# Channel maxima begin right behind the second layer's maxima, one by one amid scores, sums, output tiles and attend steps

## The chip, the core and the metric

The kernel runs on one core of a Trainium2 chip. The metric is the device time of one execution in microseconds (us), from its start to its end; less is better. Before the change three executions took 709.99, 711.8 and 715.89 us, with a median of 711.8 us.

## What is computed

Two cross-attention layers run one after the other on `x`, 4 batches of 1024 positions with 320 features. The context has 64 rows of 192 features per batch.

```python
# layer 0: 20 heads of 16 features, all 64 context rows are keys
q, k, v = x @ Wq, ctx @ Wk, ctx @ Wv
x = softmax(q k^T / 4) v @ Wo + bo + x
# layer 1: 8 heads of 40 features, 60 rows are keys, the last 4 rows (ca) are tokens
hs     = mha(x @ Wq, enc @ Wk, enc @ Wv)
ca_q1  = einsum('btc,th->bch', ca, Wq_ca)      # one query per context channel: 192 of them
ca_hs1 = mha(ca_q1[:, indices], x, x)          # keys and values are the 1024 positions
ca_hs2 = mha(ca_hs1 @ Wq, ca @ Wk_ca, ca @ Wv_ca)
out    = (hs + ca_hs2) @ Wout + b_out + x
```

The channel path (`ca_q1`, `ca_hs1`) has 8 heads x 192 channels = 1536 queries per batch against 1024 keys. Its softmax needs the largest score of each query before any exponent is taken. These are the channel maxima. The outputs are float32 and everything is kept near float32 precision by splitting operands into a high and a low part.

## The kernel before

Features lie on the partitions and positions on the free axis. A batch has two halves (`s` = 0, 1) of 512 positions. Every engine (SP, GpSimd, ScalarE, VectorE, TensorE) runs its own program, and all five programs walk the same hand-written lists of steps: `START`, then `STEADY` in a loop of three turns, then `LAST` (function `run`, L438). A step is a name with indices, and each engine does what it has under that name and skips what it has not. So the lists set, by hand, the order of the work on each in-order engine. In `STEADY` the number behind the name is 0 for batch b and 1 for batch b+1. The stretch that matters here joins the end of layer 1, half 1, of batch b with the start of layer 0, half 0, of batch b+1:

- `maxima1` (TensorE L1325, VectorE L1027): scores of 128 queries, reduced to maxima per head. `shift1` (L1335, ScalarE L779) transposes the maxima into a row operand. `scores1` has four banks of 4, 7, 4 and 4 matmuls, and ScalarE takes the exponent of each bank (L786). `sums1` (TensorE L1362) adds the exponents up. `reciprocals1` is VectorE L1033, `rec_split1` ScalarE L734 and VectorE L978. `values1` is ten matmuls in plain float32 into three banks, copied out by ScalarE L791. `normalize1`, `split_o1` and `output1` follow (three output tiles of nine matmuls, added to the residual by VectorE L1052).
- `project0`, `maxima0`, `shift0` and `attend0` do the same for layer 0. `project0` (ScalarE L699, VectorE L946) also makes SP copy the queries into a stacked operand `QS` (L507), 30 transfers a half. A quarter of `maxima0` takes two 512-column banks, and every second quarter one more bank (VectorE L955 and L963). `shift0` (TensorE L1224, ScalarE L711) lets SP spread the maxima by three transfers (L512). `attend0` has parts 0 to 6: part 0 is score banks 0 to 3, parts 1 to 3 two score banks each, part 4 the sums (L1265, 80 small matmuls), parts 5 and 6 the values.
- `channel_maxima` part m (0 to 11) is two matmuls of 512 columns, each into a bank of its own (`products`, L1181, operands `GS` and `CAS`), and two VectorE reductions (L1059). `GS` is filled by three SP transfers (L548) after `project1`. `channel_shift` (L1064, L1387) follows part 11.

PSUM has eight banks. Layer 0 goes round a ring `R0` of three, layer 1 and the channel path round a ring `R1` of three others, in the order of the lists, and two banks hold sums. TensorE may write a bank only after the use before it in the ring has been read out.

The lines that one channel part comes down to:

```python
def channel_maxima(b, part):            # TensorE
    pe.wait_ge(gs_here, b * 96 + 96 + 1)
    pe.wait_ge(blocks1_ready, b * 7 + 7)
    for m in tiles_of_part(part):       # one tile
        for s in range(2):
            products(R1, b, ("cmax", m, s), P, [(CAS[...], GS[0:3 * HT, half(s)])])
```

Of the kernel before, what the change touches and what calls it, by code (L numbers as in the profile page):

```python
# [171 lines left out]
def names_of(steps):  # L172

    for name in ring1_order(steps):
        if name[0] == "fin":
            yield from ((*name, t) for t in range(3))
        else:
# [27 lines left out]
          ("project1", 0, 1, 1), ("split0", 1, 0), ("blocks0", 1), ("project1", 0, 1, 2), ("naturals", 0, 1, 0),  # L205
          ("naturals", 0, 1, 1), ("naturals", 0, 1, 2), ("naturals", 0, 1, 3), ("maxima1", 0, 1, 0), ("load_x", 1, 1),
# [7 lines left out]
          ("channel_maxima", 0, 5), ("channel_maxima", 0, 6), ("channel_maxima", 0, 7), ("attend0", 1, 0, 2),  # L214
          ("channel_maxima", 0, 8), ("channel_maxima", 0, 9), ("attend0", 1, 0, 3), ("channel_maxima", 0, 10),
          ("channel_maxima", 0, 11), ("split0", 1, 1), ("attend0", 1, 0, 4), ("channel_shift", 0),
          ("reciprocals0", 1, 0), ("attend0", 1, 0, 5), ("rec_split0", 1, 0), ("attend0", 1, 0, 6), ("normalize0", 1, 0),
          ("channel_values", 0, 0), ("split_o0", 1, 0), ("channel_values", 0, 1), ("channel_values", 0, 2), ("output0", 1, 0, 0),
# [1396 lines left out]
```

## Time and profile before

| what | value |
|---|---|
| three executions | 709.99, 711.8, 715.89 us; median 711.8 us |
| profiled execution | 718.69 us, its span 717.0 us |
| granted TensorE clock, mean | 0.942 of full speed |
| TensorE busy | 631.1 us, 88% of the span, 3670 matmuls |
| VectorE busy | 361.9 us, 50% |
| ScalarE busy | 294.1 us, 41% |
| GpSimd busy | 91.2 us, 13% |

The span runs from the first to the last instruction. A busy TensorE is not one at its peak, because matmuls are pipelined: the modelled length of a 512-column matmul is longer than its distance to the next one, and a matmul that waits for its bank can be drawn long. The clock of the page is what the throttle granted, where 1.0 is 2.4 GHz and 0.5 is 1.2 GHz. The chain of waits follows the work that ended last back through what released it.

### The profile page before, as it was taken

The page shows a single profiled execution, that of the slowest core. Times are in us where ns is not written, and L with a number is a line of the kernel's source. Part 1 is how long each engine was busy: PE and PEld are TensorE (multiplying, and loading weights), DVE is VectorE, ACT ScalarE, POOL GpSimd, SP SyncE. Part 2 cuts the span into 40 slices and gives each one's busy share as a digit, 9 for nine tenths or more (in the row PEclk, how much of TensorE's full clock was granted, in tenths as well). Part 3 has the DMA queues.
Part 4 walks back from the last instruction along what each step waited for, and adds up shares of the span by engine and source line. Part 5 has one row for each costly group of instructions (what it writes and reads, how often), then busy time and mean ns, then how long its engine had stood idle before and what let it go on. Part 6 is the DMA issues. An engine that isn't in the chain of part 4 may idle for free.

```text
span 717.0 us, 10647 instructions
## 1 busy us (share of the span) xinstructions
PE 631.1 (88%) x3670; PEld 421.9 (59%) x3670; DVE 361.9 (50%) x657; ACT 294.1 (41%) x587; POOL 91.2 (13%) x78
## 2 busy tenths in 40 slices
PE   4898879899999898989999888989999888899795
PEld 2765656675557565665557555666547556565462
DVE  4556351756763436446663446446573446366503
ACT  2324235443354354532454445442454444433171
POOL 4241400040020003040020003032020003000000
PEclk9979888999999989999979989999999989999996
DMA  8946450025101341015100342014100331000002
GB/s 262 269 103 208 114 126 1 1 51 143 21 2 27 87 135 57 15 30 141 31 1 14 98 119 75 0 42 133 43 1 8 99 113 40 1 12 1 0 1 73
DMA packets 35278, 48.41 MB, mean 68 GB/s; under 512 B 13139, under 2 KB 17667, under 8 KB 35232
## 3 DMA queue, kind: packets, MB, share of 16 engines
q1 hardware_dynamic: 33024, 41.72, 21.5%
q0 software_dynamic: 1248, 4.72, 2.2%
q10 hardware_dynamic: 960, 1.31, 0.8%
q8 instruction: 35, 0.57, 0.4%
q14 instruction: 11, 0.09, 0.0%
HBM read 17.85 MB, written 9.60 MB: 38 GB/s over the span
## 4 chain that ended last, share of the span: by engine, by line
PE 64%; DVE 15%; ACT 7%; issue 7%; DMA 3%; ACTq 1%; SPq 1%; POOL 1%; DVEq 0%; POOLq 0%
PE bank L1181 45%; PE bank L1397 6%; DVE cmax L1059 4%; PE bank L1265 3%; DVE nmax L955 3%; PE bank L1125 2%; ACT recH L734 2%; DVE nmax L1027 1%; DMA X_sb<-in_xT 1%; ACTq L704 1%; PE bank L1224 1%; PE bank L1312 1%; DMA QS<-nmaxT 1%; PE bank L1441 1%; PE bank L1325 1%
## 5 line engine op out<-in xcount | busy, mean ns | idle before, releaser
L815 ACT ACTIVATE PO<-bank 128x384 f32<-128x384 f32 x128 | 54.1, 500 | 35.1 <-PE bank L1181 34.7
L726 ACT ACTIVATE loaded_P<-bank 128x512 f32<-128x512 f32 x80 | 43.0, 599 | 53.8 <-PE bank L1181 53.5
L1059 DVE TENSOR_REDUCE cmax<-bank 128x1 f32<-128x512 f32 x96 | 59.7, 678 | 7.9 <-PE bank L1181 7.7
L955 DVE TENSOR_REDUCE nmax<-bank 128x8 f32<-128x512 f32 x64 | 40.6, 682 | 28.7 <-PE bank L1181 28.6
L642 POOL TENSOR_TENSOR XL<-X_sb,XH 128x1024 fp32r<-128x1024 f32 x8 | 18.9, 2357 | 261.0 <-ACT XH L692 261.0
L1397 PE MATMUL bank<-PO,X1N_sb 128*64 128x192 f32 x512 | 52.0, 335 | 0.0
L1181 PE MATMUL bank<-GS_sb,CAS_sb 96*128 96x512 f32 x96 | 43.0, 488 | 7.0 <-DVE cmax L1059 3.7
L1397 PEld LDWEIGHTS bank<-PO,X1N_sb 128*64 128x64 f32 x512 | 32.6, 136 | 14.3 <-issue 9.4
L1007 DVE SCALAR_TENSOR_TENSOR X_sb<-bank,bo_sb,X_sb 128x512 f32<-128x512 f32 x24 | 18.0, 750 | 45.3 <-PE bank L1181 45.2
L1181 PE MATMUL bank<-CAS_sb,GS_sb 97*128 97x384 f32 x128 | 36.6, 375 | 2.2 <-ACT PO L815 1.8
L1019 DVE TENSOR_TENSOR q1L<-bank,q1H 128x512 fp32r<-128x512 f32 x24 | 16.6, 691 | 41.5 <-ACT q1H L767 41.5
L1181 PE MATMUL bank<-QS,KS_sb 116*128 116x512 f32 x80 | 31.3, 469 | 6.5 <-ACT loaded_P L726 4.0
L699 ACT CAST q0H<-bank 128x512 fp32r<-128x512 f32 x24 | 14.1, 586 | 55.5 <-PE bank L1181 46.7
L1181 PEld LDWEIGHTS bank<-GS_sb,CAS_sb 96*128 96x128 f32 x96 | 19.1, 200 | 29.7 <-DVE cmax L1059 11.9
L1181 PE MATMUL bank<-PO,V_sb 128*128 128x512 f32 x80 | 36.4, 601 | 0.0
L734 ACT ACTIVATE recH<-rec,group_rows 128x128 fp32r<-128x128 f32 x64 | 20.4, 391 | 37.5 <-DVE rec L1033 36.4
L1181 PE MATMUL bank<-KB0H_sb,q0H 128*128 128x512 f32 x64 | 25.9, 472 | 9.6 <-ACT q0H L699 6.0
L786 ACT ACTIVATE PO<-bank 128x512 f32<-128x512 f32 x32 | 19.2, 599 | 35.0 <-PE bank L1181 34.9
L596 POOL TENSOR_TENSOR KB1H_sb<-KT,mKB_sb 128x256 fp32r<-128x256 f32 (+1 forms) x12 | 6.7, 558 | 197.6 <-DMA VW_sb<-scratch_VW 189.1
L1181 PEld LDWEIGHTS bank<-CAS_sb,GS_sb 97*128 97x128 f32 x128 | 22.1, 188 | 15.6 <-ACT PO L815 7.7
L767 ACT CAST q1H<-bank 128x512 fp32r<-128x512 f32 x24 | 14.2, 590 | 40.7 <-PE bank L1181 40.7
L978 DVE SCALAR_TENSOR_TENSOR recL<-rec,group_rows,recH 128x128 fp32r<-128x128 f32 x64 | 24.6, 436 | 11.6 <-ACT recH L734 11.6
(172 smaller groups left out, 1303.2 us busy)
## 6 DMA issues: line engine op xcount, KB each, us to landing
QS<-q0H SPq DMA_DIRECT2D x156, 64.0 KB, 2.0
X_sb<-in_xT POOLq DMA_DIRECT2D x6, 768.0 KB, 6.1
QS<-q0L SPq DMA_DIRECT2D x64, 64.0 KB, 2.0
out_T<-x1T SPq DMA_DIRECT2D x8, 512.0 KB, 3.0
X_sb<-in_xT SPq DMA_DIRECT2D x2, 768.0 KB, 9.1
QS<-q0H ACTq DMA_DIRECT2D x20, 64.0 KB, 4.9
QS<-nmaxT SPq DMA_DIRECT2D x8, 160.0 KB
scratch_V<-early_V SPq DMA_DIRECT2D x1, 1280.0 KB, 6.8
```

What stands on the lines that cost most here:

```text
L642: nc.gpsimd.tensor_tensor(XL[:], X[:, 0:2, half(s)], XH[:, 0:2].bitcast(F32), ALU.subtract)\
L726: R0.read(nc.scalar.activation(P0[:, i], R0.bank("sT", s, i)[:], ACT.Exp, scale=SCALE0), "sT", s, i)
L734: nc.scalar.activation(recH[:, c], rec[:], ACT.Copy, scale=group_rows[:, c:c + 1]).then_inc(rec_hi, 1)
L786: R1.read(nc.scalar.activation(P1[:, p], R1.bank("sT", s, p)[:], ACT.Exp, scale=SCALE1), "sT", s, p)
L815: R1.read(nc.scalar.activation(PCA[:, n % CSLOTS], R1.bank("csT", p, kt)[:, 0:PC], ACT.Exp, scale=SCALE1), "csT", p, kt)
L955: R0.read(nc.vector.tensor_reduce(nmax0[:, qt, 8 * t:8 * t + 8], R0.bank("max", s, qt, t)[:].rearrange("p (h k) -> p h k", k=NK), axis=AX. ...
L978: nc.vector.scalar_tensor_tensor(recL[:, c], rec[:], group_rows[:, c:c + 1], recH[:, c].bitcast(F32), ALU.mult, ALU.subtract).then_inc(rec ...
L1007: R0.read(nc.vector.scalar_tensor_tensor(x, R0.bank("wo", s, t)[:], bo0[:, t:t + 1], x, ALU.add, ALU.add), "wo", s, t)
L1059: R1.read(nc.vector.tensor_reduce(cmax2[:, m, s:s + 1], R1.bank("cmax", m, s)[:], axis=AX.X, op=ALU.max), "cmax", m, s)
L1181: last = nc.tensor.matmul(ring.bank(*name)[0:rows, 0:cols], lhsT, rhs, start=(i == 0), stop=(i == len(parts) - 1))
L1265: last = nc.tensor.matmul(sums0[32 * c:32 * c + 32, 0:P], OH0[:, p], P0[:, p, P * c:P * c + P], start=(p == 0), stop=(p == PAIRS0 - 1))
L1397: last = nc.tensor.matmul(sums1[64 * i:64 * i + 64, 0:C], X1N[:, kt, head:head + 64], PCA[:, n % CSLOTS, C * i:C * i + C], start=(kt == 0) ...
```

## The change

Only the order of steps in `STEADY` changes. The channel maxima, which stood from behind `maxima0` quarter 2 on and mostly after `output1`, now start right behind the last quarter of `maxima1`. Three parts come by the end of the first two pairs of score banks, one amid `maxima0`, and the rest one by one or in pairs between later steps. `sums1` and `reciprocals1` move ahead of quarter 2 of `maxima0`, `rec_split1` ahead of quarter 3. The last output tile now stands behind part 1 of `attend0`. No instruction is added or removed. `START` and `LAST` stay.

```diff
-          ("maxima1", 0, 1, 3), ("project0", 1, 0, 2), ("shift1", 0, 1), ("scores1", 0, 1, 0), ("scores1", 0, 1, 1),
-          ("scores1", 0, 1, 2), ("scores1", 0, 1, 3), ("maxima0", 1, 0, 0), ("maxima0", 1, 0, 1),
-          ("maxima0", 1, 0, 2), ("channel_maxima", 0, 0), ("maxima0", 1, 0, 3), ("channel_maxima", 0, 1),
-          ("sums1", 0, 1), ("reciprocals1", 0, 1), ("rec_split1", 0, 1), ("values1", 0, 1), ("channel_maxima", 0, 2), ("shift0", 1, 0), ("normalize1", 0, 1),
-          ("split_o1", 0, 1), ("channel_maxima", 0, 3), ("attend0", 1, 0, 0), ("output1", 0, 1, 0),
-          ("output1", 0, 1, 1), ("output1", 0, 1, 2), ("channel_maxima", 0, 4), ("attend0", 1, 0, 1),
-          ("channel_maxima", 0, 5), ("channel_maxima", 0, 6), ("channel_maxima", 0, 7), ("attend0", 1, 0, 2),
-          ("channel_maxima", 0, 8), ("channel_maxima", 0, 9), ("attend0", 1, 0, 3), ("channel_maxima", 0, 10),
+          ("maxima1", 0, 1, 3), ("channel_maxima", 0, 0), ("project0", 1, 0, 2), ("shift1", 0, 1), ("channel_maxima", 0, 1),
+          ("scores1", 0, 1, 0), ("scores1", 0, 1, 1), ("channel_maxima", 0, 2),
+          ("scores1", 0, 1, 2), ("scores1", 0, 1, 3), ("maxima0", 1, 0, 0), ("channel_maxima", 0, 3), ("maxima0", 1, 0, 1),
+          ("sums1", 0, 1), ("reciprocals1", 0, 1), ("maxima0", 1, 0, 2), ("rec_split1", 0, 1), ("maxima0", 1, 0, 3),
+          ("values1", 0, 1), ("channel_maxima", 0, 4), ("shift0", 1, 0), ("normalize1", 0, 1),
+          ("split_o1", 0, 1), ("channel_maxima", 0, 5), ("attend0", 1, 0, 0), ("output1", 0, 1, 0), ("channel_maxima", 0, 6),
+          ("output1", 0, 1, 1), ("channel_maxima", 0, 7), ("attend0", 1, 0, 1), ("output1", 0, 1, 2), ("channel_maxima", 0, 8),
+          ("attend0", 1, 0, 2), ("channel_maxima", 0, 9), ("channel_maxima", 0, 10), ("attend0", 1, 0, 3),
           ("channel_maxima", 0, 11), ("split0", 1, 1), ("attend0", 1, 0, 4), ("channel_shift", 0),
```

## Rows read from the trace of the kernel before

**Rows 1.** The page: busy time by engine; the chain that ended last, by engine and line.
```profile
PE 631.1 (88%) x3670; PEld 421.9 (59%) x3670; DVE 361.9 (50%) x657; ACT 294.1 (41%) x587; POOL 91.2 (13%) x78
PE 64%; DVE 15%; ACT 7%; issue 7%; DMA 3%; ACTq 1%; SPq 1%; POOL 1%; DVEq 0%; POOLq 0%
PE bank L1181 45%; PE bank L1397 6%; DVE cmax L1059 4%; PE bank L1265 3%; DVE nmax L955 3%; PE bank L1125 2%; ACT recH L734 2%; DVE nmax L1027 1%; DMA X_sb<-in_xT 1%; ACTq L704 1%; PE bank L1224 1%; PE bank L1312 1%; DMA QS<-nmaxT 1%; PE bank L1441 1%; PE bank L1325 1%
```
**Rows 2.** Timeline of VectorE, first turn: start us, length us, line, operation, count, idle before.
```profile
161.68 0.70 DVE L946 TENSOR_TENSOR q0H<-bank,q0H 64x512 fp32r<-64x512 f32 x1 [0.94 <-ACT q0H L699]
167.11 2.48 DVE L955 TENSOR_REDUCE nmax<-bank 128x8 f32<-128x512 f32 x4 [4.73 <-PE bank L1181]
...
175.49 0.94 DVE L1033 RECIPROCAL rec<-bank 128x128 f32<-128x128 f32 x1
...
192.31 9.64 DVE L1059 TENSOR_REDUCE cmax<-bank 128x1 f32<-128x512 f32 x16
```
**Rows 3.** Timeline of TensorE, first turn, from the scores of layer 1 to layer 0's sums.
```profile
162.17 0.50 PE L1181 MATMUL bank<-q1H,KB1H_sb 128*128 128x512 f32 x1 [0.70 <-ACT nmaxT L779]
...
166.68 0.86 PE L1181 MATMUL bank<-KB0H_sb,q0H 128*128 128x512 f32 x3
167.86 0.50 PE L1181 MATMUL bank<-KB0H_sb,q0H 128*128 128x512 f32 x1 [0.32 <-DVE nmax L955]
...
173.47 4.56 PE L1181 MATMUL bank<-PO,V_sb 128*128 128x512 f32 x10
178.35 0.98 PE L1181 MATMUL bank<-GS_sb,CAS_sb 96*128 96x512 f32 x2 [0.31 <-ACT PO L791]
179.25 1.05 PE L1224 MATMUL bank<-ident_sb,nmax 128*20 128x128 f32 x8
...
185.17 0.86 PE L1181 MATMUL bank<-q1H,W2H 128*128 128x512 f32 x3
...
187.26 0.86 PE L1181 MATMUL bank<-q1H,W2H 128*128 128x512 f32 x3
...
200.76 3.87 PE L1265 MATMUL bank<-loaded_P,OH_sb 128*32 128x128 f32 x80
```
**Rows 4.** Timeline of ScalarE, first turn.
```profile
163.46 0.60 ACT L786 ACTIVATE PO<-bank 128x512 f32<-128x512 f32 x1 [1.34 <-PE bank L1181]
...
177.73 1.53 ACT L791 COPY PO<-bank 128x512 f32<-128x512 f32 x3
```
**Rows 5.** Timeline of SP's queue, first turn: GS, the last QS transfers, the spread maxima.
```profile
154.35 0.59 SPq L548 DMA_DIRECT2D GS_sb<-q1H  x1
...
173.11 4.39 SPq L507 DMA_DIRECT2D QS<-q0H  x7
180.94 2.55 SPq L512 DMA_DIRECT2D QS<-nmaxT  x3
```
**Rows 6.** Transfers into GS by their source line, time to landing.
```profile
DMA to landing us min/median/max: 1.9/2.0/2.5
```
**Rows 7.** Timeline of TensorE in LAST, where parts already lie amid scores.
```profile
647.21 0.63 PE L1181 MATMUL bank<-GS_sb,CAS_sb 96*128 96x512 f32 x2
648.12 0.50 PE L1181 MATMUL bank<-q1H,KB1H_sb 128*128 128x512 f32 x1 [0.28 <-ACT PO L786]
```
**Rows 8.** Timeline of TensorE: layer 0's sums in the second and third turn.
```profile
364.28 4.03 PE L1265 MATMUL bank<-loaded_P,OH_sb 128*32 128x128 f32 x80
528.12 2.39 PE L1265 MATMUL bank<-loaded_P,OH_sb 128*32 128x128 f32 x80
```
**Rows 9.** Stretches: us, PE, PEld, DVE, ACT, POOL busy (count), PEclk, DMA share, GB/s.
```profile
167.00:172.50 5.50, 4.76 (x20) 2.29 (x20) 5.39 (x9) 0.47 (x1) 0.00 (x0) 1.00 0.49 124
358.00:361.00 3.00, 3.00 (x7) 1.96 (x8) 2.63 (x5) 1.08 (x2) 0.00 (x0) 0.50 0.00 0
508.70:511.10 2.40, 1.58 (x5) 0.78 (x5) 2.40 (x5) 2.38 (x5) 0.00 (x0) 0.99 0.53 112
511.10:515.00 3.90, 3.90 (x12) 3.02 (x11) 0.93 (x3) 0.72 (x2) 0.00 (x0) 0.57 0.10 20
```

## The prediction

> **What bounds the kernel now.** I began with the page. TensorE is busy 88% of the span and holds 64% of the chain that ended last. VectorE holds 15% of it, of which the channel maxima are 4% and layer 0's maxima 3% [rows 1]. So time can come only from places where TensorE's in-order program stands behind VectorE. The timelines show where. VectorE ends layer 0's last query split at 162.38 and then sits idle for 4.73 us, while TensorE runs the scores of layer 1. From 167.11 it has more than it can do, and from 192.31 it reduces sixteen channel banks in a row in 9.64 us, 0.60 us each [rows 2]. TensorE makes such a bank in 0.23 us: an output tile of nine matmuls takes 187.26 - 185.17 = 2.09 us. From 185.17 to the sums of layer 0 at 200.76 it has 27 + 6 + 16 = 49 matmuls of 512 columns, which is 11.4 us of work in 15.59 us [rows 3]. That is 4.2 us a turn spent behind the reductions. The pattern occurs in all three turns of the loop. The change moves no work out of the kernel. It can only put reductions into VectorE's idle 4.73 us and take them from the end.
>
> **The walk.** I follow the first turn in its own times with these distances. Matmul to matmul is 0.23 us. From the start of a bank's last matmul to the start of its reader it is 0.43 us on VectorE (166.68 to 167.11) and 0.49 on ScalarE (the fourth score matmul, at 162.97, to 163.46). A reduction comes every 0.60 us, and its bank is free 0.75 us after its start: the fourth matmul of the maxima, which takes the first one's bank again, starts at 167.86, that long after 167.11 [rows 2 to 4].
>
> *Scores of layer 1.* Part 0 now stands ahead of layer 0's last projection and costs TensorE 0.47 us. GS is there: its last transfer is issued at 154.35 and lands 2.0 us later [rows 5, 6], at 156.4, and part 0's place is at about 158.95 (162.17 less the wait of 0.70, four transposes of 0.6 in all and eight matmuls of 1.9). The moved query split delays only the last six of SP's 30 QS transfers, which SP reaches long afterwards, because it issues without a gap until 177.5 [rows 5]. Part 1 rides in the 0.70 us in which TensorE waits for the transposed maxima [rows 3]: free. Part 2 behind the second score bank costs 0.47 us, and the third score bank then waits: the second's seventh matmul starts at 165.07, its exponent runs from 165.56 to 166.16 (0.60 us [rows 4]), and part 2 is out at 165.77, so some 0.45 us. In LAST, where a part already lies between two score banks, the next score bank waits 0.28 us for the same release [rows 7]. Layer 0's first maxima start at 166.68 + 0.47 + 0.47 + 0.46 = 168.08. Term **+1.40**, with three parts done.
>
> *Layer 0's maxima.* Today they take 166.68 to 173.47 = 6.79 us up to the values, with parts 0 and 1 and the sums [rows 3]. New order on VectorE: two maxima from 168.51, two channel reductions, three maxima, then the reciprocal at 172.71 (0.94 us, as at 175.49 [rows 2]), two maxima from 173.6. TensorE's second bank of quarter 3 needs the bank whose reduction starts at 173.6, so it starts at 174.35; the third needs the next, 174.95. The values start at 175.25, which is 7.17 us behind 168.08: the sums come early, but then TensorE stands behind the reciprocal. Term **+0.38**. This is new: today the reciprocal and two channel reductions lie under the values, where nothing waits for them.
>
> *Values to shift.* Today 173.47 to 179.25 = 5.78 us, because ScalarE copies the values only behind the split of the reciprocals (from 177.73), and part 2 waits for it [rows 3, 4]. In the new order the reciprocals are split by 175.1, so ScalarE keeps pace. Ten float32 matmuls (about 4.3 us of the 4.56 shown) and part 4 with one wait for the second copy give 4.85 us. Term **-0.93**. The shift of layer 0 starts at 180.10, so 0.85 us late.
>
> *Shift to output.* 185.17 - 179.25 = 5.92 us, set by SP's three transfers of the spread maxima, which start 1.7 us behind the shift [rows 3, 5]. One part lies in it before and after. QS's stream is over by then either way. Term **0**. Output starts at 186.02.
>
> *Output to sums.* 27 + 6 matmuls and six parts instead of eight: 45 matmuls, 10.5 us. Four waits remain. The second and third output tile share the bank of the one before them, and VectorE's 0.75 us addition is waited for: 0.5 us, then 0.1. Parts 8 to 11 still have only three banks and two score banks between them: 1.5 us. The sums start at 198.6, 12.6 us behind 186.02 instead of 15.59. Term **-3.0**.
>
> Sum: 1.40 + 0.38 - 0.93 + 0 - 3.0 = **-2.15 us a turn**, so -6.5 us in three turns. Everything behind the sums hangs on them in the same order (shift of the channels, reciprocals, the second half): the shift of the channel maxima, layer 0's reciprocals and values, then its second half. No queue's transfers start there that don't wait for these same steps, so I see nothing that takes the gain back. `START` and `LAST` are as before. Bounds for the terms: the first is at least 0.47 (part 0 alone has no cover) and at most 1.9; the second lies between -1 (if the early sums help) and +1.5; the last between -4.2, the whole loss of today, and -1.5. With the third term as it is, that is -5.7 to +1 us a turn, the ends hardly all at once.
>
> **The clock.** It falls to 1.2 GHz for some us inside this stretch, differently in each turn. In the second turn 358 to 361 stands at 0.50, behind the run of reductions. In the third, 511.1 to 515 stands at 0.57, behind the wait for the spread maxima, in which TensorE was busy 1.58 of 2.40 us [rows 9]. Layer 0's sums took 3.87 and 4.03 us in the first two turns and 2.39 in the third [rows 3, 8]. So falls cost the first turn 1.5 us, the second 1.6 + 1.0 (its stretch of reductions is that much longer), the third about 1.4: 5.5 us in all. On the other side, the new order leaves TensorE thin right ahead of the values: between 171.15 and 175.25 it has five matmuls, 1.2 us of work in 4.1. Today's stretch 167 to 172.5 is not so thin and kept 1.00 [rows 9]. I take falls as even, before against after, and put the rest into the rivals.
>
> The Trainium skill's page "TensorE: Matmul & The Clock Gate", section "HAM oscillation — how this bites in real kernels", says that a kernel which cycles through PSUM banks with short idles between groups of matmuls swings between the two clock levels. The trace agrees in the second turn and disagrees in the third, where the same run of reductions kept 1.00. By that rule a gap spread over more places is no gain: it speaks for the first rival below.
>
> **The basis.** The profiled execution took 718.69 us for a span of 717.0, which is 6.9 us above the median of the three timed ones (711.8). On the profile's own time the forecast is 712.2, on the median 705.3 us.
>
> **The rivals.**
> - *The clock falls ahead of the values, for a short while (0.25).* For: the 4.1 us with 1.2 us of work. Against: from 167 to 172.5, where TensorE stands behind VectorE today, the clock kept 1.00 [rows 9]. A fall as long as the third turn's costs about 1.9 us in the dense values, in every turn 5.7, and the gain is gone: 711 us.
> - *The falls behind the reductions go, and no new ones come (0.20).* For: the run of reductions, which a fall follows in two turns, shrinks from sixteen banks to eight with score banks between. Against: the wait for the spread maxima stays. Of the 5.5 us up to 4 are saved: 701 us.
> - *Slower (0.10).* Place: the values. The fall lasts as in the second turn, and values, part 4, shift and reciprocal products (4.3 + 0.5 + 0.5 + 1.4 us of full-speed work) all run at half speed: +6.7 - 2.15 = +4.5 us a turn, about 725 if in all three, 719 if in half of them. It decides against the change once more than 2.15 us of full-speed work a turn lies in the new fall.
> - *The gap isn't filled (0.10).* Score banks and parts share `R1`, and if TensorE waits for VectorE at each score bank, the 1.40 becomes 3.5: 711.8. Against: by the walk part 1's first bank is free at 163.51, when the second score bank wants it at 163.67.
>
> **How the numbers follow.** The forecast as walked has 0.35 and a range of its own of 702 to 709 us. 1% is 7.1 us, about what a measurement tells from no change, and the forecast lies just inside it. Faster by over 1% (under 704.7): 0.35 x 0.45 + nearly all of the second rival + a little = 0.37. Slower by over 1% (over 718.9): most of the slower rival, and a little from the others = 0.11. The rest, 0.52, is within. The range 699 to 714 takes in the falls gone at the low end and the short falls with 2 us of scatter at the high one.
>
> **What would show it.** In the changed kernel: channel reductions in VectorE's 4.73 us gap, three parts of them; layer 0's first maxima 5.4 us behind the first score matmul of layer 1 (4.5 today), the values 7.2 us behind these (6.8), the shift 4.85 behind the values (5.8), output 5.9 behind the shift (5.9), and layer 0's sums 12.6 behind output (15.6). The forecast is wrong if values run at a clock of 0.5, if TensorE waits for VectorE at the second or third score bank for over 0.5 us, or if the stretch from output to sums still takes over 14 us.

## The result and the profile after

| kernel | median us | runs | ratio to before, 95% interval |
|---|---|---|---|
| before | 712.33 (709.99 to 715.89) | 9 | |
| changed | 707.82 (705.66 to 711.42) | 9 | 0.9944 [0.9917, 0.9971] |

The change makes the kernel 4.5 us faster, 0.6%. The ratio is a comparison of its own and not exactly the quotient of the two medians. Two later sets gave 0.9952 [0.9926, 0.9979] and 0.9971 [0.9937, 1.0006]; the last interval just takes in no change. The forecast was 705.3 us, 6.5 below the median then shown, with a range of 699 to 714. The profiled execution took 707.82 us, with a span of 705.8 and a mean granted clock of 0.952. It is 10.9 us below that of before, more than twice what the medians differ by. Part of that is the clock, as shown below.

The chain of the page: work on VectorE's channel maxima is down from 4% to 2%.

```profile
PE 67%; DVE 13%; issue 7%; ACT 6%; DMA 3%; ACTq 2%; SPq 1%; POOL 1%; DVEq 0%; POOLq 0%
PE bank L1181 48%; PE bank L1397 6%; PE bank L1265 3%; DVE nmax L955 3%; PE bank L1125 2%; ACTq L704 2%; DVE cmax L1059 2%; DVE nmax L1027 1%; DMA X_sb<-in_xT 1%; PE bank L1224 1%; DMA QS<-nmaxT 1%; PE bank L1312 1%; ACT PO L786 1%; DVE recL L978 1%; PE bank L1441 1%
```

VectorE's timeline in the first turn, to be held against [rows 2]:

```profile
160.44 1.28 DVE L1059 TENSOR_REDUCE cmax<-bank 128x1 f32<-128x512 f32 x2
161.94 0.69 DVE L946 TENSOR_TENSOR q0H<-bank,q0H 64x512 fp32r<-64x512 f32 x1 [0.22 <-ACT q0H L699]
162.66 1.29 DVE L1059 TENSOR_REDUCE cmax<-bank 128x1 f32<-128x512 f32 x2
165.58 1.29 DVE L1059 TENSOR_REDUCE cmax<-bank 128x1 f32<-128x512 f32 x2 [1.63 <-PE bank L1181]
168.37 1.29 DVE L955 TENSOR_REDUCE nmax<-bank 128x8 f32<-128x512 f32 x2 [1.50 <-PE bank L1181]
...
172.56 0.94 DVE L1033 RECIPROCAL rec<-bank 128x128 f32<-128x128 f32 x1
...
195.06 4.86 DVE L1059 TENSOR_REDUCE cmax<-bank 128x1 f32<-128x512 f32 x8
```

The stretch that was 4.73 us of idle time holds two parts (162.66 and 165.58), a third stands just ahead of it (160.44), and the run at the end is eight banks instead of sixteen. TensorE's timeline in the first turn, against [rows 3]:

```profile
158.45 0.45 PE L1325 MATMUL bank<-KB1H_sb,q1H 128*128 128x192 f32 x3
158.73 0.68 PE L1181 MATMUL bank<-GS_sb,CAS_sb 96*128 96x512 f32 x2
...
162.51 0.47 PE L1181 MATMUL bank<-q1H,KB1H_sb 128*128 128x512 f32 x1 [0.24 <-ACT nmaxT L779]
...
165.99 0.50 PE L1181 MATMUL bank<-q1H,KB1H_sb 128*128 128x512 f32 x1 [0.22 <-ACT PO L786]
...
167.93 0.63 PE L1181 MATMUL bank<-KB0H_sb,q0H 128*128 128x512 f32 x2
...
170.20 1.08 PE L1362 MATMUL bank<-PO,OH_sb 128*32 128x128 f32 x32
171.50 1.69 PE L1181 MATMUL bank<-KB0H_sb,q0H 128*128 128x512 f32 x3 [0.22 <-DVE nmax L955]
174.11 0.51 PE L1181 MATMUL bank<-KB0H_sb,q0H 128*128 128x512 f32 x1 [0.92 <-DVE nmax L955]
174.70 0.50 PE L1214 MATMUL bank<-KB0H_sb,q0H 128*128 128x256 f32 x2
175.04 4.45 PE L1181 MATMUL bank<-PO,V_sb 128*128 128x512 f32 x10
...
179.89 1.05 PE L1224 MATMUL bank<-ident_sb,nmax 128*20 128x128 f32 x8
...
185.74 0.88 PE L1181 MATMUL bank<-q1H,W2H 128*128 128x512 f32 x3
...
188.86 0.96 PE L1181 MATMUL bank<-q1H,W2H 128*128 128x512 f32 x3 [0.37 <-DVE x1T L1052]
...
198.61 2.39 PE L1265 MATMUL bank<-loaded_P,OH_sb 128*32 128x128 f32 x80
```

Between 171.50 and 174.70 TensorE has four matmuls and stands behind VectorE. The next table reads the distances of both traces in the first turn, in us. Each is counted from start to start. Its first row compares the way from the last scores of `maxima1` (L1325) to the first score matmul of layer 1: 3.50 before, 4.06 after.

| from, to | before | after | measured | forecast |
|---|---|---|---|---|
| `maxima1` to first score, with part 0 between | 3.50 | 4.06 | +0.56 | +0.47 |
| first score to layer 0's maxima | 4.51 | 5.42 | +0.91 | +0.93 |
| maxima to values | 6.79 | 7.11 | +0.32 | +0.38 |
| values to shift | 5.78 | 4.85 | -0.93 | -0.93 |
| shift to output | 5.92 | 5.85 | -0.07 | 0 |
| output to sums | 15.59 | 12.87 | -2.72 | -3.0 |
| sum | | | -1.93 | -2.15 |

In three turns that is 5.8 us. The clock adds to it in this pair of profiles. Before, it fell to 1.2 GHz at the end of the reductions in two turns, and layer 0's sums took 3.87 and 4.03 us. Now they take 2.39 in all three turns. But the second turn shows something new: the values take 6.15 us where they took 4.56 in every turn of before.

```profile
333.17 6.15 PE L1181 MATMUL bank<-PO,V_sb 128*128 128x512 f32 x10
```

Its windows (us, PE, PEld, DVE, ACT, POOL busy with counts, clock, DMA share, GB/s), the first two in the first turn, the third in the second:

```profile
171.00:173.50 2.50, 1.77 (x15) 0.57 (x6) 2.50 (x5) 0.00 (x0) 0.00 (x0) 1.00 0.40 102
173.50:175.00 1.50, 0.81 (x3) 0.49 (x4) 1.47 (x5) 1.28 (x4) 0.00 (x0) 1.00 0.40 100
...
333.20:336.80 3.60, 3.60 (x7) 1.50 (x6) 2.54 (x6) 0.39 (x1) 0.00 (x0) 0.55 0.41 101
```

The third window is in the second turn's values, and the granted clock there is 0.55. This is the first rival's mechanism, in one turn of three in this profile.

### The profile page after: what moved, and what is told of

Read it like the earlier page. It is cut to its first block, busy times and chain, and to the rows that moved or that the text cites. A ratio compares the mean times of both kernels' runs of the same rounds, so it can differ in the third digit from the quotient of the medians.

```text
span 705.8 us, 10650 instructions
## 1 busy us (share of the span) xinstructions
PE 620.1 (88%) x3670; PEld 416.2 (59%) x3670; DVE 363.7 (52%) x657; ACT 294.8 (42%) x587; POOL 91.5 (13%) x78
## 3 DMA queue, kind: packets, MB, share of 16 engines
q10 hardware_dynamic: 960, 1.31, 0.8%
## 4 chain that ended last, share of the span: by engine, by line
PE 67%; DVE 13%; issue 7%; ACT 6%; DMA 3%; ACTq 2%; SPq 1%; POOL 1%; DVEq 0%; POOLq 0%
PE bank L1181 48%; PE bank L1397 6%; PE bank L1265 3%; DVE nmax L955 3%; PE bank L1125 2%; ACTq L704 2%; DVE cmax L1059 2%; DVE nmax L1027 1%; DMA X_sb<-in_xT 1%; PE bank L1224 1%; DMA QS<-nmaxT 1%; PE bank L1312 1%; ACT PO L786 1%; DVE recL L978 1%; PE bank L1441 1%
## 5 line engine op out<-in xcount | busy, mean ns | idle before, releaser
L1059 DVE TENSOR_REDUCE cmax<-bank 128x1 f32<-128x512 f32 x96 | 60.6, 680 | 18.2 <-PE bank L1181 18.0
L1181 PE MATMUL bank<-GS_sb,CAS_sb 96*128 96x512 f32 x96 | 38.3, 453 | 4.6 <-DVE cmax L1059 2.8
L1181 PE MATMUL bank<-CAS_sb,GS_sb 97*128 97x384 f32 x128 | 36.6, 375 | 2.1 <-ACT PO L815 1.8
L1181 PE MATMUL bank<-PO,V_sb 128*128 128x512 f32 x80 | 37.7, 620 | 0.0
L1181 PE MATMUL bank<-KB0H_sb,q0H 128*128 128x512 f32 x64 | 26.4, 476 | 12.1 <-ACT q0H L699 5.9
L1181 PE MATMUL bank<-QS,KS_sb 116*128 116x512 f32 x80 | 30.1, 453 | 6.8 <-ACT loaded_P L726 4.0
L978 DVE SCALAR_TENSOR_TENSOR recL<-rec,group_rows,recH 128x128 fp32r<-128x128 f32 x64 | 26.1, 465 | 10.1 <-ACT recH L734 10.0
L1181 PEld LDWEIGHTS bank<-CAS_sb,GS_sb 97*128 97x128 f32 x128 | 22.0, 188 | 15.6 <-ACT PO L815 7.7
L1181 PEld LDWEIGHTS bank<-GS_sb,CAS_sb 96*128 96x128 f32 x96 | 18.1, 192 | 19.4 <-DVE cmax L1059 6.5
```

What stands on the lines that cost most here:

```text
L978: nc.vector.scalar_tensor_tensor(recL[:, c], rec[:], group_rows[:, c:c + 1], recH[:, c].bitcast(F32), ALU.mult, ALU.subtract).then_inc(rec ...
L1059: R1.read(nc.vector.tensor_reduce(cmax2[:, m, s:s + 1], R1.bank("cmax", m, s)[:], axis=AX.X, op=ALU.max), "cmax", m, s)
L1181: last = nc.tensor.matmul(ring.bank(*name)[0:rows, 0:cols], lhsT, rhs, start=(i == 0), stop=(i == len(parts) - 1))
```

## The experiments

All were timed against before in three sets. A set shares a chip and the runs of before: e0 to e3, e4 to e7, e8 to e11. In e0 to e3 and in e11 the file has eight lines less ahead of the functions, so L1173 there is L1181 elsewhere, and L1051 is L1059. The compact diffs show the steps of `STEADY` as c (a channel part), o (an output tile), a (an attend part), s and m0 (second layer's score banks, layer 0's quarters), rcp1 and rsp1 (`reciprocals1` and `rec_split1`); "..." stands for steps left out because they are the same. The minus line is the change's order unless said otherwise. "Where the clock is full" means that no fall lies in the distance named.

### e0: the change again

The file is the changed one.

> The changed kernel once more, as the neighbour of the next three on the same chip. Theory (the walk): by the traces of before and after, the stretch from layer 1's scores to layer 0's sums is 1.9 to 2.0 us shorter in each of three turns where the clock stays at 2.4 GHz, so -5.9 us; with as many clock falls as before, the ratio is 0.992. Rival (new clock falls ahead of the values eat part of it in most executions): ratio 0.994 to 0.996, and in the profile one turn or more whose ten value matmuls take over 6 us instead of 4.5.

Measured: 709.03 us, ratio 0.9952 [0.9926, 0.9979]. The stretch is as in the profile after (maxima to values 7.11, values to shift 4.85 and output to sums 12.85 us where the clock is full). The clock fell in the values of two of three turns; in the second the values took 6.15 us. The ratio lies where the rival put it.

### e1: only the early three

```diff
-  s0 s1 c s2 s3 m0.0 c m0.1 sums1 rcp1 m0.2 rsp1 m0.3 values1 c shift0 ... c a0 o0 c o1 c a1 o2 c a2 c c a3 c
+  s0 s1 c s2 s3 m0.0 m0.1 m0.2 c m0.3 c sums1 rcp1 rsp1 values1 c shift0 ... c a0 o0 o1 o2 c a1 c c a2 c a3 c
```

> The order of before, but channel parts 0, 1 and 2 stand where the change puts them (behind the second layer's maxima, behind its shift, behind its second score bank), and each later place takes the next parts, so that three places at the end are gone. Sums, reciprocals and output tiles stay as before. Theory (filling VectorE's idle 4.7 us is what pays, the spreading behind it pays little): layer 0's first maxima 1.4 us later, output to sums 12.3 to 12.6 us instead of 15.6, net -1.5 to -1.8 us a turn, ratio 0.993 to 0.995. Rival (the one-by-one spreading amid output and attend pays most): net under -0.6 us a turn, ratio 0.998 to 1.000.

Measured: 708.63 us, 0.9921 [0.9894, 0.9948]. Maxima 5.43 us behind the first score, values 6.80 later as before, output to sums 11.90 in all three turns. With +0.92 for scores to maxima, the 0.56 ahead of the first score and -3.69 that is -2.2 us a turn, more than the theory's 1.8, and more than the 1.93 of the whole change. No fall lies in the stretch in this profile. In three turns the schedule is thus 6.6 us shorter, and the median is 4.4 us lower than that of before in this set. VectorE ends with ten banks in a row:

```profile
191.95 6.05 DVE L1051 TENSOR_REDUCE cmax<-bank 128x1 f32<-128x512 f32 x10
```

### e2: only the late spreading

```diff
+  (order of before up to a0) o0 c o1 c a1 o2 c a2 c c a3 c c c
```

> The order of before up to attend part 0, no channel part early; behind that the eight remaining parts are laid one by one amid the three output tiles and the attend steps. Theory (filling the gap pays): VectorE still has sixteen reductions and three additions to do from output on, 11.6 us that can begin 2 us after output, so output to sums 14 us or more instead of 15.6, -1.0 to -1.5 us a turn, ratio 0.995 to 0.997, less than the early three give. Rival (spreading pays most): output to sums under 13.3 us and ratio 0.993 or less.

Measured: 712.98 us, 0.9986 [0.9956, 1.0016]. Output to sums takes 15.26, 15.26 and 15.24 us against 15.59: 0.3 us less, below even the theory's 1.0. TensorE's timeline says why:

```profile
188.33 0.96 PE L1173 MATMUL bank<-q1H,W2H 128*128 128x512 f32 x3 [0.38 <-DVE x1T L1044]
...
194.77 2.20 PE L1173 MATMUL bank<-GS_sb,CAS_sb 96*128 96x512 f32 x4
...
198.36 2.20 PE L1173 MATMUL bank<-GS_sb,CAS_sb 96*128 96x512 f32 x4 [0.18 <-DVE cmax L1051]
200.49 4.06 PE L1257 MATMUL bank<-loaded_P,OH_sb 128*32 128x128 f32 x80
```

Two output tiles with one part between them use the same bank of the ring of three, and the second waits for the addition. VectorE idles 1.2 to 1.5 us ahead of each addition anyway, and twelve reductions still come at the end in a row. The sums run at half the clock in all three turns (4.06 us). So the gain comes from the filling of the gap (2.2 us a turn in e1) and hardly from the spreading (0.3).

### e3: second layer's sums put back

```diff
-  m0.0 c m0.1 sums1 rcp1 m0.2 rsp1 m0.3 values1
+  m0.0 c m0.1 m0.2 m0.3 sums1 rcp1 rsp1 values1
```

> The changed kernel with the second layer's sums, reciprocals and their split put back behind all four quarters of layer 0's maxima; the channel parts stay where the change has them. Theory (the walk: moving them early costs 0.4 us ahead of the values and gives 0.9 behind them): the values start within 0.4 us of the changed kernel's place, but the copies of the values wait again for the split, so layer 0's shift starts 0 to 0.6 us later; no stretch ahead of the values is as thin, so no clock fall there; ratio to before 0.991 to 0.995. Rival (the early sums pay): shift 0.9 us or more later a turn, ratio 0.996 or more.

Measured: 713.47 us, 1.0007 [0.9977, 1.0037]. All of the gain is gone, as the rival had it: in the first turn the shift starts 1.6 us later behind the first maxima than in the changed kernel. The theory failed where it saw no clock fall ahead of the values: there was one in all three turns. Maxima to values took 8.55, 8.53 and 8.54 us, not 7.1. In the third turn a second fall behind the spread maxima made output to sums 14.29 us.

```profile
170.90 0.47 PE L1206 MATMUL bank<-KB0H_sb,q0H 128*128 128x256 f32 x2 [0.20 <-DVE nmax L947]
172.60 2.59 PE L1173 MATMUL bank<-KB0H_sb,q0H 128*128 128x512 f32 x4 [1.23 <-DVE nmax L947]
174.99 0.80 PE L1206 MATMUL bank<-KB0H_sb,q0H 128*128 128x256 f32 x2
175.72 1.94 PE L1354 MATMUL bank<-PO,OH_sb 128*32 128x128 f32 x32
```

The 32 small matmuls of the sums take 1.94 us here and 1.08 in the changed kernel, and the clock was 0.58 from 174 to 176. Without the sums in the middle, TensorE has only six matmuls between 170.9 and 175. Amid the change's channel parts, moving the sums early is thus worth 1.4 us up to the values in a turn in which the changed kernel has no fall of its own; the slower sums alone are 0.9 of it. The walk saw nothing of that, because it went by distances at the full clock.

### e4: values ahead of layer 0's last two quarters

```diff
-  m0.1 sums1 rcp1 m0.2 rsp1 m0.3 values1 c shift0 normalize1
+  m0.1 sums1 rcp1 rsp1 c values1 m0.2 m0.3 normalize1 shift0
```

> The changed kernel with the ten value matmuls and the split ahead of quarters 2 and 3 of layer 0's maxima, and the spread of the reciprocals ahead of layer 0's shift: 4.3 us of TensorE work lie over VectorE's reductions. Channel part 4 stands ahead of the values. Theory (TensorE loses 3 us a turn behind the reductions ahead of the values, and the dense work can cover them): layer 0's shift starts 0.5 to 1.0 us sooner behind its first maxima than in the changed kernel (11.96 us there), so 0.991 to 0.993 to before. Rival (the wait only moves behind the values, where VectorE still owes quarters 2 and 3): shift no sooner, ratio 0.995 to 0.997.

Measured: 720.86 us, 1.0107 [1.0065, 1.0149]: slower, worse than the rival. Maxima to shift took 16.0 us instead of 11.96.

```profile
172.07 1.88 PE L1181 MATMUL bank<-PO,V_sb 128*128 128x512 f32 x4
176.23 4.54 PE L1181 MATMUL bank<-PO,V_sb 128*128 128x512 f32 x6 [2.27 <-DVE cmax L1059]
```

The edit made VectorE split the reciprocals ahead of part 4's reductions, which so begin at 175.49, and the second value bank takes the bank of the first of them again. TensorE waited 2.27 us in the middle of the values, and VectorE then idled 4.26 us until the late matmuls of quarter 2. Each engine stood behind the other in turn. The dense work is good cover only if no bank in it hangs on the reductions it is to cover. Falls have a share in the loss too: in each of the three turns the clock fell in the values right behind this wait (176 to 181 stands at 0.66 in the first turn), and again behind the score banks of layer 0 (190 to 194 at 0.57). So output to sums took 14.39, 14.43 and 14.03 us where the change has 12.86.

### e5: five parts early

The minus line is e1's order.

```diff
-  s0 s1 c s2 s3 ... o0 o1 o2 c a1 c c a2 c a3 c
+  s0 c s1 c s2 c s3 ... o0 o1 o2 c a1 c a2 a3 c
```

> The order of e1_early_three with two more parts early: one behind each of layer 1's first three score banks. Three parts then stand behind output instead of five. Theory (a part costs TensorE 0.47 us and a wait of 0.2 to 0.3 us wherever VectorE is idle, and 1.2 us where it is behind): scores to layer 0's maxima 6.7 to 6.9 us instead of 5.43, output to sums 9.7 to 10.2 instead of 11.9, net -0.4 to -0.9 us a turn against e1, ratio 0.989 to 0.991. Rival (VectorE's idle time is used up, or the score banks wait for VectorE in the ring of three): scores to maxima over 7.3 us, no gain over e1.

Measured: 707.88 us, 0.9925 [0.9892, 0.9958], as e1. Scores to maxima took 7.35 us (+1.92), output to sums 10.20 (-1.7) in the first turn, where the clock is full; in the other two it fell behind the wait for the spread maxima, and they took 11.48 and 11.64. The rival is right: the gap is used up. The two added parts cost TensorE 0.96 us each in the scores, twice their 0.47 us of work: the third and the fourth score bank each wait for an exponent, and the parts' own second banks for a bank of the ring.

### e6: the wait ahead of the values filled

```diff
-  m0.2 rsp1 m0.3
+  m0.2 rsp1 pad m0.3
+def pad(b, s):                    # TensorE
+    R1.wait_free(pe, b, "pv", s, 0)
+    for _ in range(6):
+        nc.tensor.matmul(R1.bank("pv", s, 0)[:], CAS[0:3 * HT, 0:P], GS[0:3 * HT, half(0)], start=True, stop=True)
```

> The changed kernel with six more matmuls of 512 columns between quarters 2 and 3 of layer 0's maxima, where TensorE waits for VectorE. Their result goes to the bank of the first values, which overwrite it, so nothing that is used changes. Theory (the clock falls ahead of the values because TensorE is thin there): 1.4 us of work in a wait of 1.5 us move the values by less than 0.2 us, and the clock stays at 1.00 from there through the values in all three turns, ratio 0.991 to 0.994. Rival (falls have nothing to do with this stretch, or the filling delays the second bank of quarter 3): falls in the values as often as in the changed kernel (3 of 6 turns so far), or values 0.5 us later, ratio 0.995 or more.

Measured: 707.1 us, 0.9912 [0.9883, 0.9941], with 18 matmuls more. TensorE's timeline in the first turn (L1387 are the added ones):

```profile
169.31 1.09 PE L1181 MATMUL bank<-KB0H_sb,q0H 128*128 128x512 f32 x2 [0.22 <-DVE nmax L955]
170.24 1.56 PE L1387 MATMUL bank<-GS_sb,CAS_sb 96*128 96x512 f32 x6
171.64 0.78 PE L1181 MATMUL bank<-KB0H_sb,q0H 128*128 128x512 f32 x2
172.50 0.50 PE L1214 MATMUL bank<-KB0H_sb,q0H 128*128 128x256 f32 x2
172.84 4.46 PE L1181 MATMUL bank<-PO,V_sb 128*128 128x512 f32 x10
```

The added work fits into the wait: maxima to values is 7.10, as in the change. The values take 4.46 us in all three turns. In the third turn the clock fell later, in the first output tile, and output to sums took 14.40 us there and 12.86 in the other two.

### e7: early three and the spreading

```diff
+  (order of e1 up to a0) o0 c o1 c a1 o2 c a2 c a3 c
```

> The order of e1_early_three up to attend part 0, and behind it the change's order: parts one by one between output tiles and attend steps (five parts). It differs from e1 only in the spreading. Theory (spreading between the output tiles gives nothing: two output tiles then share a bank and wait for the addition, which eats what VectorE's earlier start gives): output to sums 11.4 to 12.1 us, e1 has 11.9; ratio within 0.001 of e1's 0.992. Rival (with fewer parts left, spreading makes TensorE the bound): 10.6 to 11.2 us, ratio 0.989 to 0.990.

Measured: 706.99 us, 0.9903 [0.9871, 0.9934]. Output to sums took 11.68 us where the clock is full, against e1's 11.90, as the theory had it. The ratio is 0.0018 below e1's, which is from another set and within both intervals.

### e8 to e11: fills and repeats on one chip

e8 is e7 with matmuls in the wait for SP's spread maxima; e9 is e7, e10 is e6 and e11 the changed kernel once more.

```diff
 def scores(p):
+    if not isinstance(b, int) and s == 0 and p in (1, 3):
+        R0.wait_free(pe, b, "sT", s, p)
+        for _ in range(2 if p == 1 else 3):
+            nc.tensor.matmul(R0.bank("sT", s, p)[:], CAS[0:3 * HT, 0:P], GS[0:3 * HT, half(0)], start=True, stop=True)
```

> e7_early_and_spread with two more matmuls ahead of the second and three ahead of the fourth score bank of layer 0, half 0, where TensorE waits for SP's spread maxima. Their results go to the bank that the real score overwrites, so nothing that is used changes. In e7's trace the clock fell behind this wait in one of three turns, in e5's in two. Theory (falls follow thin stretches): no fall behind this wait in any turn, output no later than 5.95 us behind the shift, ratio 0.001 to 0.002 below that of e7 beside it. Rival (the wait isn't thin enough to matter, or the added matmuls delay the score banks): same ratio as e7 or more, output over 6.1 us behind the shift.

> e7_early_and_spread once more, beside the other three of this set. Theory: 0.990 to 0.992 to before, below the change by 0.002 to 0.004, because it makes the same early use of VectorE but leaves no thin stretch ahead of the values. Rival (the two orders are equal and the sets differ by chance): within 0.001 of the change.

> e6_filled_wait once more (the change with six more matmuls in the wait ahead of the values), beside the change itself. Theory: the only thing it takes away is the clock fall in the values, 1.7 us in about half of the turns, so 2 to 3 us below the change's median, and no fall there in the profile. Rival: the same median as the change within 1 us.

> The changed kernel once more, as the neighbour of the other three. Ratio to before 0.993 to 0.996, and a clock fall in the values in one or two of three turns.

| kernel | median us (lowest to highest) | runs | ratio, 95% interval |
|---|---|---|---|
| e11 change | 710.0 (708.08 to 712.81) | 10 | 0.9971 [0.9937, 1.0006] |
| e10 change, wait filled | 705.72 (703.94 to 709.35) | 6 | 0.9897 [0.9861, 0.9933] |
| e9 early three and spreading | 704.81 (702.55 to 711.22) | 8 | 0.9870 [0.9838, 0.9901] |
| e8 the same, score wait filled | 704.94 (702.86 to 706.95) | 6 | 0.9878 [0.9844, 0.9912] |

The changed kernel with its wait filled is 4.3 us below the change beside it, more than the 2 to 3 expected, and their intervals just don't overlap. The second turn's values in e11 and then in e10:

```profile
333.79 6.15 PE L1173 MATMUL bank<-PO,V_sb 128*128 128x512 f32 x10
```

```profile
334.87 4.45 PE L1181 MATMUL bank<-PO,V_sb 128*128 128x512 f32 x10
```

Over all profiles the clock fell in the values in 4 of 9 turns of the change (after, e0, e11) and in none of 6 turns with the wait filled (e6, e10). Behind the wait for the spread maxima it is the other way round: there it fell in one of the 9 turns (the third of e11, output to sums 14.40 us) and in two of the 6 (14.40 in e6, 14.33 in e10). From the last scores of `maxima1` to layer 0's sums a turn takes 41.09 us in the mean of the 9 and 40.66 in that of the 6. So the profiles show 1.3 us of the 4.3 in this stretch, and where the rest comes from is not shown.

In e9 the clock fell behind the score wait in two of three turns (as in one of e7's). In e8 it fell in none, with this in the second turn, first e9 and then e8 (L1248 are the added ones):

```profile
343.29 0.73 PE L1181 MATMUL bank<-QS,KS_sb 116*128 116x512 f32 x2 [0.39 <-DMA QS<-nmaxT]
344.49 0.50 PE L1181 MATMUL bank<-QS,KS_sb 116*128 116x512 f32 x1 [0.46 <-DMA QS<-nmaxT]
344.82 1.32 PE L1181 MATMUL bank<-q1H,W2H 128*128 128x512 f32 x3
```

```profile
342.22 0.63 PE L1248 MATMUL bank<-GS_sb,CAS_sb 96*128 96x512 f32 x2
342.77 0.73 PE L1181 MATMUL bank<-QS,KS_sb 116*128 116x512 f32 x2
343.48 0.96 PE L1248 MATMUL bank<-GS_sb,CAS_sb 96*128 96x512 f32 x3
344.28 0.40 PE L1181 MATMUL bank<-QS,KS_sb 116*128 116x512 f32 x1
344.51 0.86 PE L1181 MATMUL bank<-q1H,W2H 128*128 128x512 f32 x3
```

The medians are equal all the same. Output starts 6.07 us behind the shift instead of 5.86, between what theory and rival had, so the added matmuls cost 0.2 us a turn, and what the falls they remove are worth in the median lies within the scatter of these few runs. Whether e8 gains anything stays open.

e7 and e9 are one kernel: 0.9903 and 0.9870. It beats before in both sets, and the change in the one set in which the two stood side by side (e9 against e11).

## Why the prediction was right, and where its size was off

**What bounds it.** Right. TensorE's time behind the channel reductions was the place: output to sums fell from 15.59 to 12.87 us.

**The walk.** All terms hold within 0.3 us [rows 2 to 4]: +1.47 for the scores (forecast 1.40), +0.32 (0.38), -0.93 (-0.93), -0.07 (0), -2.72 (-3.0). The scores cost 0.07 more because part 1 isn't quite free: the first score matmul starts 1.39 us behind the transposes instead of 1.31. The last term is 0.3 too large. The walk had output at 186.02 and the sums at 198.6. The trace of after runs 0.22 us ahead of that of before, so in the walk's times output started at 185.96 and the sums at 198.83.

**What pays.** The prediction summed the early parts and the spreading in one term. e1 and e2 part them: the early three alone give 2.2 us a turn, the late spreading alone 0.3. Both together, with the sums left late, give 2.4 (e7: 39.65 us from `maxima1` to layer 0's sums, before 42.09), and the change 1.93 (40.16). Against e7 the change wins 0.6 us a turn up to the shift by its early sums, as the walk had it (0.55), and loses 1.2 behind output, where it has one channel part more (12.87 us instead of 11.68). Whether early sums with that part placed early too would be better still was not tried.

**The clock.** The step that was mis-sized is "I take falls as even". The schedule alone is 5.8 us; 4.5 were measured in the first pair, 4.0 and 2.7 in the later sets. The falls behind the reductions went (the sums took 2.39 us in every turn of the profile after), but the clock now falls in the values in 4 of 9 turns, at 1.6 to 1.7 us each, where the first rival had 1.9. e6 and e10 point to the thin stretch ahead of the values as what brings these falls: with work put into the wait, and nothing else changed, none is left in 6 turns, which is few turns to tell from 4 in 9, and the median of e10 is 4.3 us below the change beside it. So the first rival's mechanism was real, in about half of the turns instead of in all, and the first half of the second rival's was too. The prediction weighed them against one another as if one had to hold alone.

How much of the shortfall these falls explain stays open. In e1, whose profile has no fall in the stretch, only 4.4 of 6.6 us came through to the median as well. The mean granted clock of the timed executions is not lower in the change than in before (0.949 against 0.946 in the set of e0, 0.951 against 0.946 in that of e11), and not higher with the wait filled (0.950 in e10).

The Trainium skill's page "TensorE: Matmul & The Clock Gate" says that short idles between groups of matmuls that cycle through banks make the clock swing. It says so in the section "A second HAM failure mode: psum-queue depth-cycling", the one behind the section that the prediction names. For the stretch ahead of the values the trace agrees (e3: a fall in three of three turns; e6 and e10: none once it is filled). For e1, whose waits there are short too (0.33 and 0.19 us in the first turn), it does not: none in three turns.

**The slower rival and the empty one.** A long fall over values, shift and products didn't occur in any profile of the change. The prediction's 719 us for such a fall in half of the turns leaves out that the other turns still gain: 711.8 + 1.5 x 4.5 - 1.5 x 2.15 is 715. The gap was filled: three parts lie where the walk put them.

**The profiles' difference.** The spans of the two profiled executions differ by 11.2 us, the medians by 4.5. From the last scores of `maxima1` to the end of layer 0's sums the three turns differ by 9.6 us: 5.8 by the schedule, and some 3.8 because before's profile had falls in this stretch in all three turns and that of after in one. The rest lies elsewhere. Before's profiled execution lay 6.4 us above its median, so the prediction's basis, the median, was the right one.

## What to carry to other kernels

Count the reductions an engine owes at the end of a stretch and move as many as fit into the gap it has at the start; laying the rest out finely behind gave next to nothing here (0.3 us a turn), because each piece waits for the same engine. When a move takes waits from one place and gathers others in one spot, look for how few matmuls are left there: here such a stretch right ahead of dense work was followed by a fall of the clock in 4 of 9 turns, at 1.6 to 1.7 us each. A wait that can't be removed can be filled with matmuls into a bank that is overwritten next, if they fit inside it: in e10 that paid, in e8 no gain was seen.

## What was not expected of the hardware

The changed kernel with eighteen added matmuls was faster, 705.72 us against 710.0 beside it. And e3, which differs from the change only in where the sums and what hangs on them lie, had the clock down ahead of the values in three of three turns, while the change had a fall near there in 4 of 9.
